# SiLU of q, k and v on ScalarE alone, with hand-written loads of its two activation table sets, in a gated delta rule layer

## The chip, the cores and the metric

The kernel runs on the 8 cores of one Trainium2 chip. Each core takes two of the 16 sequences and all heads and experts; the cores exchange nothing. The metric is the device time in microseconds of the slowest core, from the first to the last instruction and what lies around them.

## The reference

The input x is 16 sequences of 256 tokens of 256 values. After a layer norm there are two branches, whose results are added to x:

```python
q = silu(conv4(xn @ Wq)); k = silu(conv4(xn @ Wk)); v = silu(conv4(xn @ Wv))   # 16 heads of 128
g = exp(-softplus(xn @ Wfa @ Wfb + dt_bias) * exp(A_log))                      # a decay per token, head and channel
beta = sigmoid(xn @ Wb)
q = q * rsqrt(sum(q*q) + 1e-6) * 128**-0.5;  k = k * rsqrt(sum(k*k) + 1e-6)
S = S * g_t;  S = S + k_t (v_t - k_t S) beta_t;  o_t = q_t S                   # over the 256 tokens
out = (o * rsqrt(mean(o*o) + 1e-6) * norm_w * sigmoid(xn @ Wga @ Wgb)) @ Wo
ffn = (silu(xn @ t(Wup).T) * (xn @ t(Wgate).T)) @ t(Wdown).T                   # t: ternary weights
```

`conv4` is a causal convolution over four tokens with weights of each channel.

## The kernel before

**Tiles.** Channels of a head lie on the 128 partitions, the 512 tokens of the core's two sequences along a row, so q, k, v and the gate of a head are tiles of 128x512 in fp32. The recurrence is computed in chunks of 128 tokens. Within a chunk, products of scaled keys and queries are built by doubling levels (1, 2, 4, to 128): at each level VectorE scales one half of every block of KQ by the gate's decay (`up`, L1107), POOL the other half of KL (L1429), TensorE multiplies them (`level`, L419; `level64`, L427; `level128`, L435), and VectorE writes the result into the triangular matrices L and AQc (`masks`, L1123 and L1127). The triangular matrix is then inverted by doubling too: for each h TensorE forms M (`inv_m`, L444), ScalarE copies it out of PSUM (L823), TensorE multiplies it with the inverse so far (`inv_t`, L460, for h = 32 also L462), and VectorE adds the result to Tm and Tt (L1152, L1156). Solves, the output, its norm and its gate follow.

**The pipeline.** The work of a head is cut into stages, and a `step` of each engine's program takes head a at the level stage, head b = a - 1 at the inverse and the solve, head c = a + 1 at projection, convolution and gate, head d = a - 2 at the output's norm, and e = a + 2 at the split of its weights into a high and a low part. There are 16 steps, one to a head, after a start for the whole core and for head 0; the feed-forward branch lies in the start and in step 0. The order on each engine is the order of the text of the program. Engines wait for each other only by semaphores: `now(engine, u, ...)` waits for what unit u has done, `before` for the unit ahead of it (so that a buffer is free), `older` for the one before that.

**Order around the change.** ScalarE's `step` before: M of h = 2; the two reads of the gate's projection (L772, L773); the first tap of the convolution of k (`tap`, L767); M of 4; the gate's Exp and Ln (L778, L783); tap of q; M of 8; `tanh(a, "v")` (L796); the squares of the queries (L810); M of 16; `gate_out(c)`, the exponential (L789) that needs POOL's sum (`gate_sum`, L1434) and gives the decay G; `tanh(c, "k")`; the split's high part (L894); the output gate's tanh (L882); M of 32 (L823); `tanh(c, "q")`; tap of v; M of 64 and the copies of the inverse; the solves, level 128 and the norm of v; squares of the keys. VectorE computes SiLU from the tanh: with th = tanh(acc/2), `kq = (th + 1) * acc` (L1069), which is twice the SiLU. The factor 2 is taken out again by scaled constants: `QK_EPS` is 4e-6 in place of 1e-6, and `norms` writes `ssk4`, a quarter of the key's norm, for POOL's power of v (`nh`). VectorE's product for v stands behind `masks` of level 16 of its own step, those for k and q behind `masks` of level 32, ahead of `up(a, 64)`, which scales the last part of KQ that `level128` reads. TensorE reads k and q in `diagonal` (L389), in `level(c, 1)` and, through squares, in `key_norms`; it reads v in `v_turn` (L400).

TensorE's `step` has between the levels the projections of the next head (`proj`, L353 to L355), `gate2` (L522) behind the level-16 products, and then M of 32, level 32, the inverse products of 32, the last part of the projection of v, M of 64, level 64, the 64-block inverse (`inv_t64`, L479), level 128, the solves. POOL's `step` has its halves of the levels, `gate_sum(c)` behind level 8, and behind level 32 the split's low part (L1466), which reads ScalarE's high part; in step 0 the gate's sum stands behind the split.

ScalarE can evaluate only the functions of the table set that it has loaded. Before, no load is written in the program: the compiler places one ahead of each activation whose function isn't in the loaded set. This gives a load ahead of Ln (L783) and one ahead of the next tanh (L796) in every step.

Of the kernel before, what the change touches and what calls it, by code (L numbers as in the profile page):

```python
# [64 lines left out]
LN_EPS = 1e-5  # L65
QK_EPS = 4e-6
O_EPS = 1e-6
# [20 lines left out]
def build(nc, x_d, wh_d, wgb_d, sm_d, wfg_d, wb_d, wo_d, nw_d, wup_d, wgt_d, wdn_d, const_d, out_d):  # L88

    ctx = ExitStack()  # L90
    with ctx:
        def sb(name, shape, dt=F32):

            return ctx.enter_context(nc.sbuf_tensor(name, shape, dt))
# [41 lines left out]
        def free_slots(h0, n):  # L136
# [6 lines left out]
        acc = sb("acc", [P, 3, TOK])  # L143
        th = sb("th", [P, 3, TOK])
        kq = sb("kq", [P, 2, TOK])
# [17 lines left out]
        ssk = sb("ssk", [P, NC])  # L163
        ssk4 = sb("ssk4", [P, NC])
        rec = sb("rec", [P, NC])
# [40 lines left out]
                   "rb_mm", "gg_mm"],  # L206
            "ACT": ["tap_k", "tap_q", "tap_v", "g_read", "g_exp", "g_ln", "g_ready", "tanh_k", "tanh_q", "tanh_v",
                    "ksq_ok", "v_norm", "q64_ok", "aq_ok", "ax_ok",
                    "m2_ok", "m4_ok", "m8_ok", "m16_ok", "m32_ok", "m64_ok", "t64_ok", "u0_ok", "u1_ok", "osq_ok", "sg_ok",
                    "wh_hi"],  # L210
            "DVE": [f"cv{j}_{n}" for j in (1, 2, 3) for n in "kqv"]
# [53 lines left out]
        def before(eng, u, *names):  # L265

            for n in names:
                if u.n > 0:
                    eng.wait_ge(S[n], value(n, u.n - 1))
# [489 lines left out]
        def _(act):  # L759
            A = nc.scalar.activation  # L760

            def tap(u, n):

                i, c0 = {"k": (0, C_K), "q": (1, C_Q), "v": (2, C_V)}[n]
                now(act, u, "sm_ok", f"proj_{n}")
                before(act, u, f"silu_{n}")
                A(acc[:, i, :], conv_bank(u, i)[:, :], ACT.Copy, scale=sm[:, c0 + 3:c0 + 4]).then_inc(S[f"tap_{n}"], 1)  # L767
# [22 lines left out]

            def tanh(u, n):

                i = "kqv".index(n)
                now(act, u, f"cv3_{n}")
                before(act, u, f"silu_{n}")
                A(th[:, i, :], acc[:, i, :], ACT.Tanh, scale=0.5).then_inc(S[f"tanh_{n}"], 1)  # L796

# [98 lines left out]
            def step(a, b, c, d, e, p):  # L896

                if b:
                    inv_m(b, 2)
                if c:  # L900
                    gate_parts(c)
                spare(a.h, 2)
                if c:
                    tap(c, "k")
                if b:
                    inv_m(b, 4)
                if c and a.h > 0:
                    gate_exp(c)
                    gate_ln(c)
                spare(a.h, 4)  # L910
                if c:
                    tap(c, "q")
                if b:
                    inv_m(b, 8)
                tanh(a, "v")
                query_squares(a, p)
                spare(a.h, 8)
                if b:
                    inv_m(b, 16)
                if c and a.h > 0:  # L920
                    gate_out(c)
                spare(a.h, 16)
                if c:
                    tanh(c, "k")
                if e:
                    split(e, p)
                if b:
                    gate2(b)
                    inv_m(b, 32)
                if c:  # L930
                    tanh(c, "q")
                spare(a.h, 32)
                if c and a.h == 0:

                    gate_exp(c)
                    gate_ln(c)
                if c:
                    tap(c, "v")
                if c and a.h == 0:
                    gate_out(c)  # L940
                if b:
                    inv_m64(b)
                    whole_chunks(b)
                if b:
                    inv_t64(b)
                level64(a, p)
                queries(a, p)
                spare(a.h, 64)
                if b:
                    solve(b, 1 - p, 0)  # L950
                level128(a, p)
                v_norm(a, p)
                if b:
                    solve(b, 1 - p, 1)
                if c:
                    key_copies(c)
                if b:
                    out_sq(b)
# [44 lines left out]
            def first_head(gu, first):  # L1003
# [8 lines left out]
                gate_ln(first)  # L1012
                tanh(first, "k")
                gate_out(first)
                now(act, gu, "ga_mm")
                A(gaT[:, :], bM[:, :], ACT.Copy).then_inc(S["ga_ok"], 1)
                tap(first, "v")
                tanh(first, "q")
                split(Unit(1), 1)
# [5 lines left out]

            gu, first = whole, Unit(0)
            constant_wait(act)
            A(smalls[:, :, C_A], smalls[:, :, C_A], ACT.Exp).then_inc(S["decay_ok"], 1)
# [16 lines left out]
        def _(ve):  # L1045
# [11 lines left out]

            def silu(u, i):

                n = "kqv"[i]  # L1060
                now(ve, u, f"tanh_{n}")
                if i == 0:
                    before(ve, u, "diag_mm", "lv1_mm", "kl2", "ksq_ok", "kq1")
                elif i == 1:
                    before(ve, u, "diag_mm", "kq1")
                else:
                    before(ve, u, "vT_mm")
                dst = vv[:, :] if i == 2 else kq[:, i, :]
                STT(dst, th[:, i, :], 1.0, acc[:, i, :], ALU.add, ALU.mult).then_inc(S[f"silu_{n}"], 1)  # L1069

            def first(u):
# [10 lines left out]
            def norms(u, p):  # L1082

                now(ve, u, "ssk_mm")
                before(ve, u, "nh_ok")
                TS(ssk[:, :], first_columns(bY[:, NC * H:]), QK_EPS, None, ALU.add)
                TS(ssk4[:, :], first_columns(bY[:, NC * H:]), QK_EPS, 0.25, ALU.add, ALU.mult).then_inc(S["ssk_ok"], 1)
                now(ve, u, "ssk_ok")
# [96 lines left out]
            def step(a, b, c, d, e, p):  # L1185
# [3 lines left out]
                masks(a, p, 1)  # L1189
                fill = {2: ("", "k1"), 4: ("k2", "k3"), 8: ("", "q1"), 16: ("q2", "q3"), 32: ("", "01")}  # L1190

                def between(what):

                    if what == "01":
                        silu(c, 0)
                        silu(c, 1)
                    elif what:
                        conv(c, what[0], int(what[1]))

                for h in LEVELS[1:]:  # L1200
# [11 lines left out]
                    if h == 4 and a.h == 1:  # L1212
                        residual(1)
                    if h == 16:
                        silu(a, 2)
                    if c:
# [126 lines left out]
            def first_head(gu, u):  # L1343
# [7 lines left out]
                ternary(0, 1)  # L1351
                silu(u, 0)
                silu(u, 1)
                ternary(1, 0)
# [46 lines left out]
        def _(gp):  # L1401
# [39 lines left out]
            def norms(u):  # L1441

                now(gp, u, "ssk_ok")
                before(gp, u, "v_norm")
                GT(nh[:, :], ssk4[:, :], const(K_HALF, NC), ALU.pow).then_inc(S["nh_ok"], 1)

# [147 lines left out]
```

## Time and profile before

| what | value |
|---|---|
| median of 3 runs | 580.08 us (579.84 to 580.08) |
| span of the profiled execution, slowest core | 579.7 us (577.1 to 579.7 over the cores) |
| busy share of TensorE, weight loads, VectorE, ScalarE, POOL | 90%, 72%, 76%, 59%, 55% |
| mean granted clock of TensorE, slowest core | 0.976 |
| steps 1 to 14, start to start | 27.9 us (step 1), then 29.4 to 29.7 us |
| step 0 with the feed-forward branch | 51.3 us |

The time of the profiled execution itself is given by its span; the runs' median is 0.4 us above it. The profile is that of the slowest core. Times in the rows are microseconds from its first instruction, unless marked ns. PE is TensorE's matmuls, PEld its weight loads, DVE VectorE, ACT ScalarE, POOL GpSimd; an L with a number is a line of the kernel. In square brackets stands how long the engine was idle ahead of an instruction and what ended that.

### The profile page before, as it was taken

Reading aid. Unit: us, or ns where it says so; the run is one execution under the profiler, and the core shown is the slowest. Engines: PE = TensorE matmul, PEld = TensorE weight load, DVE = VectorE, ACT = ScalarE, POOL = GpSimd, SP = SyncE. Lnnn points to the kernel's source line nnn. Section 1 sums busy time; section 2 is a strip of 40 time slices with the busy share of each in tenths; the row PEclk is TensorE's granted clock in tenths of the full one; section 3 lists DMA queues with packets and bytes.
Section 4 is the critical chain, followed back from the end, with each engine's and each line's share of the span. In section 5 each row is a group of like instructions: output and inputs, shape, how many; then the busy total and the mean of one; then the engine's idle time right before and its main releaser. Section 6 shows DMA issues by size and latency. Waiting matters only on the chain.

```text
span 579.7 us, 17022 instructions; the slowest of 8 cores (577.1 to 579.7 us)
## 1 busy us (share of the span) xinstructions
PE 523.8 (90%) x6482; PEld 417.4 (72%) x6482; DVE 439.4 (76%) x949; ACT 341.8 (59%) x688; POOL 320.8 (55%) x438
## 2 busy tenths in 40 slices
PE   2778769999999999999989999999899999999996
PEld 1467658687877777777777777777777777877774
DVE  5997697979797979787878787888888888743212
ACT  3545474767675757575757676767666766614220
POOL 2058484666565757575757575757575757352101
PEclk9977798999999999999999999999999999999999
DMA  8710000100000000101010101010101000000001
GB/s 252 258 38 2 0 33 1 27 13 18 22 10 31 7 33 7 33 8 34 6 34 6 34 6 34 6 34 7 33 6 34 7 2 3 7 1 7 1 1 38
DMA packets 6416, 16.48 MB, mean 28 GB/s; under 512 B 960, under 2 KB 3136, under 8 KB 5824
## 3 DMA queue, kind: packets, MB, share of 16 engines
q1 hardware_dynamic: 6336, 15.39, 8.5%
q8 instruction: 53, 0.87, 0.6%
q14 instruction: 27, 0.22, 0.1%
HBM read 14.86 MB, written 0.52 MB: 27 GB/s over the span
## 4 chain that ended last, share of the span: by engine, by line
PE 53%; DVE 24%; issue 16%; DMA 2%; ACT 2%; POOL 1%; DVEq 1%; SPq 1%; POOLq 0%; ACTq 0%
PE bank L419 8%; DVE kq L1069 5%; PE bank L444 5%; PE bank L460 5%; PE bank L353 5%; DVE acc L1056 4%; PE bank L435 3%; DVE KQ L1107 3%; PE bank L354 3%; PE bank L355 3%; PE bank L528 3%; PE bank L682 2%; PE bank L535 2%; DMA slots<-wgt_dram 2%; PE bank L510 2%
## 5 line engine op out<-in xcount | busy, mean ns | idle before, releaser
L1421 POOL TENSOR_TENSOR G<-G 128x256 f32<-128x256 f32 (+2 forms) x96 | 59.5, 620 | 104.6 <-PE bank L419 70.8
L1056 DVE SCALAR_TENSOR_TENSOR acc<-bank,sm,acc 128x510 f32<-128x510 f32 x144 | 106.5, 740 | 6.3 <-ACT acc L767 5.0
L1107 DVE TENSOR_TENSOR KQ<-KQ,G 128x512 f32<-128x512 f32 (+1 forms) x112 | 76.7, 684 | 11.1 <-PE bank L419 8.2
L1429 POOL TENSOR_TENSOR KL<-KL,G 128x256 f32<-128x256 f32 x96 | 74.2, 772 | 10.7 <-PE bank L427 10.7
L767 ACT ACTIVATE acc<-bank,sm 128x512 f32<-128x512 f32 x48 | 33.0, 687 | 62.0 <-issue 50.3
L1439 POOL TENSOR_TENSOR osq<-osq,qsq 128x512 f32<-128x512 f32 x16 | 20.4, 1273 | 85.7 <-ACT osq L888 85.7
L444 PEld LDWEIGHTS bank<-Tm,L 64*64 64x64 f32 x1280 | 44.0, 134 | 32.4 <-issue 31.4
L419 PE MATMUL bank<-KQ,KL 128*64 128x64 f32 x1280 | 55.7, 230 | 7.7 <-DVE AQc L1113 4.9
L460 PE MATMUL bank<-M,Tt 64*64 64x64 f32 x1152 | 60.0, 224 | 0.0
L419 PEld LDWEIGHTS bank<-KQ,KL 128*64 128x64 f32 x1280 | 45.0, 139 | 19.8 <-issue 15.8
L444 PE MATMUL bank<-Tm,L 64*64 64x64 f32 x1280 | 54.5, 224 | 1.4 <-DVE Tm L1152 0.3
L823 ACT ACTIVATE M<-bank 128x256 f32<-128x256 f32 x80 | 30.3, 379 | 42.6 <-PE bank L444 42.6
L460 PEld LDWEIGHTS bank<-M,Tt 64*64 64x64 f32 x1152 | 47.1, 134 | 9.1 <-issue 3.7
L1152 DVE TENSOR_TENSOR Tm<-bank,Tm 128x128 f32<-128x128 f32 (+1 forms) x80 | 22.9, 286 | 36.3 <-PE bank L460 31.8
L353 PE MATMUL bank<-xh,whi 128*128 128x512 f32 x96 | 47.9, 499 | 1.4 <-DVE acc L1056 1.0
L1466 POOL TENSOR_TENSOR wlo<-wraw,whi 128x896 fp32r<-128x896 f32 x16 | 39.9, 2496 | 5.8 <-ACT whi L894 5.8
L1452 POOL TENSOR_TENSOR mb<-cst,b2n 128x128 f32<-128x128 f32 x96 | 38.2, 418 | 6.3 <-DVE b2n L1094 6.2
L1069 DVE SCALAR_TENSOR_TENSOR kq<-th,acc 128x512 f32<-128x512 f32 x32 | 40.5, 1305 | 0.0
L354 PE MATMUL bank<-xl,whi 128*128 128x512 f32 x96 | 38.5, 401 | 0.0
L796 ACT ACTIVATE th<-acc 128x512 f32<-128x512 f32 x48 | 30.1, 627 | 13.8 <-DVE acc L1056 13.6
L355 PE MATMUL bank<-xh,wlo 128*128 128x512 f32 x96 | 38.1, 397 | 0.0
L682 PE MATMUL bank<-wo,OG 128*128 128x256 f32 x128 | 34.8, 395 | 0.8 <-DVE OG L1183 0.8
(158 smaller groups left out, 1280.7 us busy)
## 6 DMA issues: line engine op xcount, KB each, us to landing
wraw<-wh_dram SPq DMA_DIRECT2D x16, 448.0 KB, 3.2
wo<-wo_dram SPq DMA_DIRECT2D x1, 2048.0 KB, 20.2
slots<-wup_dram SPq DMA_DIRECT2D x1, 1024.0 KB, 9.8
slots<-wgt_dram SPq DMA_DIRECT2D x1, 1024.0 KB, 12.8
slots<-wdn_dram SPq DMA_DIRECT2D x1, 1024.0 KB, 14.9
wgb<-wgb_dram SPq DMA_DIRECT2D x16, 64.0 KB, 1.8
xt<-x_dram SPq DMA_DIRECT2D x1, 512.0 KB, 3.7
out_dram<-xt SPq DMA_DIRECT2D x2, 256.0 KB, 2.0
```

Of the source, the lines that this page charges most:

```text
L353: mm(bnk[:, :], whi[p][:, cols], hi, start=first, stop=False)
L354: mm(bnk[:, :], whi[p][:, cols], lo, start=False, stop=False)
L355: return mm(bnk[:, :], wlo[p][:, cols], hi, start=False, stop=last)
L419: last = mm(bnk[rows, c * H:(c + 1) * H].rearrange("p (k n h) -> p k n h", k=2, h=h), left[:, t0:t0 + H], right, start=True, stop=True)
L444: last = mm(bM[rows, c * H:(c + 1) * H], L[p][rows, LEVELS.index(h), c, :], Tm[rows, c, :], start=True, stop=True)
L460: last = mm(bT[rows, c * H:(c + 1) * H], Tt[rows, c, :], M[rows, c, :], start=True, stop=True)
L682: last = mm(out_cols(out_bank, c), OG[:, u.h, c * P:(c + 1) * P], wo[:, u.h, :], start=(u.h == 0 and c % 2 == 0), stop=(u.h == HEADS - 1 a ...
L1056: STT(a, s, sm[:, c0 + 3 - j:c0 + 4 - j], a, ALU.mult, ALU.add).then_inc(S[f"cv{j}_{n}"], 1)
L1069: STT(dst, th[:, i, :], 1.0, acc[:, i, :], ALU.add, ALU.mult).then_inc(S[f"silu_{n}"], 1)
L1107: TT2(o, o, g, ALU.mult).then_inc(S[f"kq{2 * h}"], 1)
L1421: GT(G[2 * h][:, :].unsqueeze(2), g2[:, :, 0, :], g2[:, :, 1, :], ALU.mult)
L1429: GT(o, s, g, ALU.mult).then_inc(S[f"kl{2 * h}"], 1)
```

## The change

SiLU of q, k and v is one activation with the function Silu on ScalarE, which writes kq or vv; VectorE's products, the tile th and the semaphores tanh_k, tanh_q and tanh_v go. The result is now SiLU itself, not twice it, so `QK_EPS` is 1e-6 and `ssk4` is dropped. SiLU of v moves from behind M of 8 to behind `gate_out(c)`. Two table loads are written by hand: the set with Ln and Exp behind `gate_parts(c)` (in steps 2 to 14; once at the very start, once in step 0), and the set with Silu (and tanh) behind `gate_out(c)` (in the start and in steps 1 to 14). Hand-written loads take the place of all automatic ones.

```diff
-QK_EPS = 4e-6
+QK_EPS = 1e-6
...
-        th = sb("th", [P, 3, TOK])
-        ssk4 = sb("ssk4", [P, NC])
...
+            def log_tables():
+                nc.scalar.preload_act_table_set("natural_log_exp_and_others")
+            def silu_tables():
+                nc.scalar.preload_act_table_set("silu_and_others")
...
-            def tanh(u, n):
+            def silu(u, n):
                 i = "kqv".index(n)
                 now(act, u, f"cv3_{n}")
-                before(act, u, f"silu_{n}")
-                A(th[:, i, :], acc[:, i, :], ACT.Tanh, scale=0.5).then_inc(S[f"tanh_{n}"], 1)
+                if n == "k":
+                    before(act, u, "diag_mm", "lv1_mm", "kl2", "ksq_ok", "kq1")
+                elif n == "q":
+                    before(act, u, "diag_mm", "kq1")
+                else:
+                    before(act, u, "vT_mm")
+                dst = vv[:, :] if n == "v" else kq[:, i, :]
+                A(dst, acc[:, i, :], ACT.Silu).then_inc(S[f"silu_{n}"], 1)
...
                 if c:
                     gate_parts(c)
+                    if a.h > 1:
+                        log_tables()
...
                 if b:
                     inv_m(b, 8)
-                tanh(a, "v")
                 query_squares(a, p)
                 spare(a.h, 8)
                 if b:
                     inv_m(b, 16)
                 if c and a.h > 0:
                     gate_out(c)
+                    silu_tables()
+                silu(a, "v")
                 spare(a.h, 16)
                 if c:
-                    tanh(c, "k")
+                    silu(c, "k")
                 if e:
                     split(e, p)
                 if b:
                     gate2(b)
                     inv_m(b, 32)
                 if c:
-                    tanh(c, "q")
+                    silu(c, "q")
                 spare(a.h, 32)
                 if c and a.h == 0:
+                    log_tables()
                     gate_exp(c)
                     gate_ln(c)
...
                 gate_exp(first)
                 gate_ln(first)
-                tanh(first, "k")
-                gate_out(first)
                 now(act, gu, "ga_mm")
                 A(gaT[:, :], bM[:, :], ACT.Copy).then_inc(S["ga_ok"], 1)
+                gate_out(first)
+                silu_tables()
+                silu(first, "k")
                 tap(first, "v")
-                tanh(first, "q")
+                silu(first, "q")
...
             gu, first = whole, Unit(0)
+            log_tables()
             constant_wait(act)
...
-                STT(dst, th[:, i, :], 1.0, acc[:, i, :], ALU.add, ALU.mult).then_inc(S[f"silu_{n}"], 1)
...
-                TS(ssk[:, :], first_columns(bY[:, NC * H:]), QK_EPS, None, ALU.add)
-                TS(ssk4[:, :], first_columns(bY[:, NC * H:]), QK_EPS, 0.25, ALU.add, ALU.mult).then_inc(S["ssk_ok"], 1)
+                TS(ssk[:, :], first_columns(bY[:, NC * H:]), QK_EPS, None, ALU.add).then_inc(S["ssk_ok"], 1)
...
-                fill = {2: ("", "k1"), 4: ("k2", "k3"), 8: ("", "q1"), 16: ("q2", "q3"), 32: ("", "01")}
+                fill = {2: ("", "k1"), 4: ("k2", "k3"), 8: ("", "q1"), 16: ("q2", "q3"), 32: ("", "")}
...
-                    if h == 16:
-                        silu(a, 2)
...
-                silu(u, 0)
-                silu(u, 1)
...
-                GT(nh[:, :], ssk4[:, :], const(K_HALF, NC), ALU.pow).then_inc(S["nh_ok"], 1)
+                GT(nh[:, :], ssk[:, :], const(K_HALF, NC), ALU.pow).then_inc(S["nh_ok"], 1)
```

## Rows read from the trace of the kernel before

**Rows 1.** Busy time by stretch, heads 7 to 14: start:end, length, busy of each engine

```profile
301.00:507.00 206.00, 196.36 (x2681) 156.77 (x2681) 170.17 (x387) 138.55 (x279) 127.69 (x181) 1.00 0.05 16
```

**Rows 2.** Waits of TensorE over the run: us in total, times, longest

```profile
PE bank L435 <- DVE KQ L1107: 14.6, 14, 3.0
...
PE bank L419 <- DVE AQc L1113: 4.9, 13, 0.6
```

**Rows 3.** Timeline of TensorE, one step: start, length, instruction

```profile
280.39 0.69 PE L419 MATMUL bank<-KQ,KL 128*64 128x64 f32 x16
...
286.78 0.27 PE L460 MATMUL bank<-M,Tt 64*64 64x64 f32 x1
...
290.41 0.68 PE L479 MATMUL bank<-Tt,M 64*64 64x64 f32 x8
291.97 1.13 PE L435 MATMUL bank<-KQ,KL 128*128 128x256 f32 x4 [0.89 <-DVE KQ L1107]
```

**Rows 4.** Timeline of ScalarE, the same step

```profile
280.52 0.38 ACT L823 ACTIVATE M<-bank 128x256 f32<-128x256 f32 x1
280.92 1.28 ACT L796 ACT_TABLE_LOAD   x1
282.21 0.63 ACT L796 ACTIVATE th<-acc 128x512 f32<-128x512 f32 x1
...
283.27 0.36 ACT L823 ACTIVATE M<-bank 128x256 f32<-128x256 f32 x1
283.78 0.72 ACT L789 ACTIVATE G<-gbuf,sm 128x512 f32<-128x512 f32 x1
284.41 0.61 ACT L796 ACTIVATE th<-acc 128x512 f32<-128x512 f32 x1
284.93 0.93 ACT L894 ACTIVATE whi<-wraw 128x896 fp32r<-128x896 f32 x1
285.77 0.57 ACT L882 ACTIVATE sg<-bank 128x512 f32<-128x512 f32 x1
286.27 0.38 ACT L823 ACTIVATE M<-bank 128x256 f32<-128x256 f32 x1
```

**Rows 5.** Groups of instructions of ScalarE: busy us, mean ns, idle before

```profile
L783 ACT ACT_TABLE_LOAD x16 | 20.5, 1283 | 0.3
```

**Rows 6.** Timeline of VectorE, the first head and the same step

```profile
31.88 2.59 DVE L1302 TENSOR_SCALAR wup<-slots,wthr 128x1024 fp32r<-128x1024 f32 x1
...
288.99 2.59 DVE L1069 SCALAR_TENSOR_TENSOR kq<-th,acc 128x512 f32<-128x512 f32 x2
291.50 0.41 DVE L1107 TENSOR_TENSOR KQ<-KQ,G 128x256 f32<-128x256 f32 x1
```

**Rows 7.** Timeline of POOL, step 0 and the same step

```profile
84.23 0.85 POOL L1429 TENSOR_TENSOR KL<-KL,G 128x128 f32<-128x128 f32 x1
...
282.47 1.28 POOL L1434 TENSOR_TENSOR gbuf<-gbuf,grel 128x512 f32<-128x512 f32 x1
...
287.68 2.54 POOL L1466 TENSOR_TENSOR wlo<-wraw,whi 128x896 fp32r<-128x896 f32 x1
```

**Rows 8.** Timeline of TensorE, step 0

```profile
49.43 0.38 PE L655 MATMUL bank<-xh,wup 128*128 128x256 f32 x1 [1.74 <-DVE fu L1242]
...
64.64 1.12 PE L419 MATMUL bank<-KQ,KL 128*64 128x64 f32 x16
...
75.21 0.69 PE L419 MATMUL bank<-KQ,KL 128*64 128x64 f32 x16 [1.72 <-POOL KL L1429]
...
85.41 2.08 PE L435 MATMUL bank<-KQ,KL 128*128 128x256 f32 x4 [3.05 <-DVE KQ L1107]
```

**Rows 9.** Slices of 1 us in step 0; granted clock is third from the end

```profile
50.00:51.00 1.00, 1.00 (x7) 1.00 (x6) 0.00 (x0) 0.00 (x0) 0.88 (x2) 0.53 0.00 0
...
53.00:54.00 1.00, 1.00 (x11) 0.53 (x11) 0.38 (x2) 1.00 (x3) 0.15 (x1) 0.76 0.03 8
...
76.00:77.00 1.00, 1.00 (x10) 1.00 (x11) 1.00 (x2) 0.24 (x1) 1.00 (x2) 1.00 0.09 25
```

More of the change, by code:

```diff
@@ L206, in build @@
                    "rb_mm", "gg_mm"],
-            "ACT": ["tap_k", "tap_q", "tap_v", "g_read", "g_exp", "g_ln", "g_ready", "tanh_k", "tanh_q", "tanh_v",
+            "ACT": ["tap_k", "tap_q", "tap_v", "g_read", "g_exp", "g_ln", "g_ready", "silu_k", "silu_q", "silu_v",
                     "ksq_ok", "v_norm", "q64_ok", "aq_ok", "ax_ok",
@@ L211, in build @@
             "DVE": [f"cv{j}_{n}" for j in (1, 2, 3) for n in "kqv"]
[1 row of a table removed]
+                   + ["ssk_ok", "rec_ok", "b2_ok", "kq1", "kq2", "kq4", "kq8",
                       "kq16", "kq32", "kq64", "kq128", "ev0", "ev1", "ev2", "ev4", "ev8", "ev16", "ev32",
@@ L1056, in conv @@
                 STT(a, s, sm[:, c0 + 3 - j:c0 + 4 - j], a, ALU.mult, ALU.add).then_inc(S[f"cv{j}_{n}"], 1)
[L1058 to L1068, printed above, removed]
-                STT(dst, th[:, i, :], 1.0, acc[:, i, :], ALU.add, ALU.mult).then_inc(S[f"silu_{n}"], 1)
             def first(u):
@@ L1189, in step @@
                 masks(a, p, 1)
-                fill = {2: ("", "k1"), 4: ("k2", "k3"), 8: ("", "q1"), 16: ("q2", "q3"), 32: ("", "01")}
+                fill = {2: ("", "k1"), 4: ("k2", "k3"), 8: ("", "q1"), 16: ("q2", "q3"), 32: ("", "")}
                 def between(what):
[L1194 to L1197, printed above, removed]
+                    if what:
                         conv(c, what[0], int(what[1]))
```

1 row of the table PER_HEAD is left out of this document.

## The prediction

> **What bounds the kernel now.** I read the busy time by stretch first. Over seven heads TensorE is busy 95% of the time [rows 1], so it sets the pace, and only its idle gaps and its clock can be won or lost. Second, its waits over the whole run: apart from the start there are two steady ones [rows 2]. It waits 14 times, 14.6 us, ahead of the 128-level products (L435) for VectorE's last scaling of KQ; one of these is the 3.05 us of step 0 [rows 8], so the other 13 are 0.89 us each [rows 3]. It waits 13 times, 4.9 us, ahead of the level-2 products for AQc. Third, I followed one step (a head, 29.4 us) in order of time on each engine, to see what stands close behind TensorE without making it wait yet. That is ScalarE: from 280.52 to 286.65 it works without a pause, and the M copy of level 32 ends at 286.65, while TensorE starts the products that read it (L460 and L462 for h = 32) at 286.78, straight behind the work before [rows 3, 4]. So the slack of ScalarE there is 0.13 us, of which a part is the signal's way. POOL's sum of the gate ends at 282.47 + 1.28 = 283.75 [rows 7], and the exponential that needs it starts at 283.78 [rows 4].
>
> **What VectorE loses.** One product for v and two for k and q per head. The two of k and q stand directly ahead of the scaling of KQ at 291.50 that releases L435, 2.59 us for both [rows 6], twice what the product of v takes, while POOL's split of the weights runs 287.68 to 290.22 [rows 7] beside them. Without them that scaling starts when the 64-level products are in, and these end where the next products (L479) start, at 290.41 [rows 3]. Then L435 is released by the scaling of 0.41 us (290.5 to 290.9) or by POOL's of 0.47 beside it, and by L479 itself, done near 291.0. So it starts at about 291.1 in place of 291.97: **0.87 us a head** is won, not the 3.2 us that VectorE sheds. What is late next is L479 and POOL. The small instruction dropped from the norms (ssk4) is 0.08 us from start to start ahead of AQc, on the second steady wait: **0.08 us a head**.
>
> **What ScalarE gets.** The number of its activations stays: three SiLU for three tanh. Every activation over 128x512 in SBUF without a pointer operand takes 0.61 to 0.63 us here, whichever the function [rows 4]; no row shows SiLU, so I bound it by 0.6 and 0.72 (the exponential with a pointer scale) and take 0.63, the row of the same shape. The table loads fall from 33, 16 of them ahead of Ln [rows 5], to 30; they stay two per head. What changes is **where the second one stands**. Before, it and tanh of v lie at 280.92 and 282.21, in a stretch in which ScalarE would wait for TensorE's level-16 products in any case: the next M copy starts at 283.27, when these are in. After, both come behind the exponential, which can't come earlier, since POOL's sum stands behind POOL's level 8 and that behind TensorE's. The order from there, with steps from start to start in [rows 4]: exponential 283.78 to 284.50; table load 1.28 and 0.02 around it, 285.80; SiLU of v 0.53, 286.33; SiLU of k 0.52, 286.85; split 0.84, 287.69; sigmoid's tanh 0.50, 288.19; M copy 0.38, 288.57. It ended at 286.65 before. TensorE is idle from 286.78 to about 288.65: **1.87 us a head lost**. The first load, moved to the front of the step, lies where ScalarE waits for the projection of k with more time than a load takes, and costs nothing; if that wait were gone, it would cost its 1.28.
>
> What is queued behind: on TensorE everything, since it runs in order; on VectorE the updates of Tm and Tt; on ScalarE SiLU of q, which now ends near 289.1 and is read some 4 us later by the diagonal products. The split's high part ends 1.9 us later, at 287.8, and POOL, which took it at 287.68 only because of its own level 32, starts 0.1 later; its result is read at 296. SP's loads of weights follow that by the same 0.1. vv, written near 286.9, is read after L435. None of this is on the path. The 0.87 us is still won after the stall, as it hangs on VectorE's order alone.
>
> **The sum without the clock.** Per step 1.87 - 0.87 - 0.08 = +0.92. Thirteen steps (heads 1 to 13) have all of it: +12.0. In step 14 there is no split (0.84 less), so +0.1. Step 15 and the tail lack the SiLU of a next head: 0. In the start and step 0 VectorE is the bound, and there the change gains. The two products of the first head go (some 0.6 us each), and the threshold work behind them, 2.59 us at 31.88 beside POOL's split [rows 6], now starts before the split, but its twin behind it meets it in its place: I take -1.4, between -1.2 and -3. In step 0, L435 waits 3.05 us until 85.41; VectorE would be ready at 82.5, but POOL's own scaling ends at 84.23 + 0.85 = 85.08 behind the gate's sum [rows 7, 8], or some 0.6 earlier if VectorE doesn't disturb it: -1.0, between -0.3 and -2. Together: 12.0 + 0.1 - 2.4 = +9.7.
>
> **The clock.** In the steady part the granted clock is 1.00 (2.4 GHz) and the longest steady gap 0.89 us. The stall makes a gap of 1.87. Two gaps of nearly that length are in step 0 [rows 8]: after the one of 1.74 us that ended at 49.43 the clock fell to 0.50 (1.2 GHz) at about 50.06 and came back at about 53.5 [rows 9]; after the one of 1.72 us that ended at 75.21 it stayed at 1.00 [rows 9]. So a fall happens in some of the heads. One of two did it, and the new stall is longer than either: I take somewhat more than half, 8 of 13, between 0 and 13. The price of one: 16 level products take 1.12 us at 1.2 GHz [rows 8] and 0.69 at 2.4 [rows 3], so 3.4 us at the low level cost 3.4 x (1 - 0.69/1.12) = 1.3 us. That is +10.4.
>
> The span of the profiled execution is 579.7 us and the median of the runs 580.08, 0.4 above. 579.7 + 9.7 + 10.4 + 0.4 = **600.2, I say 600 us**.
>
> **A rule against the trace.** In this trace a table load takes 1.28 us, starts 0.02 us after the activation before it ends, and the activation behind it starts 0.01 us after [rows 4]. The Trainium skill ("ScalarE: Activation LUTs", What ACT_TABLE_LOAD costs) charges a drain of about 1.38 us besides the 1.28 for every switch of set. By that rule the sum would be another 13 x 1.38 = 17.9 us longer, 618 us. The trace does not bear it out for the automatic loads.
>
> **The rivals.**
> (a) Stall, but the clock holds, as after the gap of 1.72 us: 580.1 + 9.7 = 590. For it: no fall anywhere in the steady part, other than in the first 93 us. Against: the other gap, which is of the same length, did it.
> (b) Faster: ScalarE is not late. Its place is the M copy of level 32; the price is the stall itself. It decides if the copy comes by 286.8 + 0.9, which gives no change within the steps, and wholly if it comes by 286.8: then 13 x 0.95 + 0.9 + 2.4 = 15.7 is won, 564.4 us. For it: VectorE is 76% busy and sheds 3.2 us per head, ScalarE is at 59%, and POOL's operations beside VectorE's get shorter (up to 0.5 us of the one ahead of the sum). Against: 1.87 us are needed, and the order on ScalarE is fixed by the program.
> (c) A hand-written load costs twice an automatic one, as it isn't placed by the same program: 1.28 more [rows 5] in 13 heads is 16.6, and with TensorE idle for 3.15 us the clock falls in the other five heads too, 6.5: 600 + 16.6 + 6.5 = 623. No row shows it. (The page named above, whose drain would cost about as much, speaks for it.)
> (d) The change does not do what it says: SiLU as one activation is slower than the functions shown. By 0.1 us each, two of them ahead of the copy, 0.2 x 13 = 2.6 us more, inside the range; far more is not to be seen in any row.
> (e) Stall and gain cancel: 580.
>
> **How the numbers follow.** Stall with falls of the clock 0.51, stall without (a) 0.27, (b) 0.11, (c) 0.05, (d) with a large price 0.03, (e) 0.03. The likeliest gives 600. The range takes in (a) with 2.4 us more gain at the start than taken, less 2 for a shorter POOL, 585, and up to 13 falls with a 0.2 us longer stall in each, 612. A difference under 0.2% (1.2 us) can't be told from none here. Faster 0.11, same 0.03, slower 0.86.
>
> **What would show it.** In the profile after: in each step TensorE idle for 1.7 to 2.0 us ahead of L460 or its like for h = 32, released by ScalarE's M copy; the idle time ahead of L435 gone except in step 0; ScalarE's second load between the gate's exponential and SiLU of v; SiLU at 0.63 us; steps of 30.3 us with the clock at 1.00, and of 31.6 where it fell; low clock in the row of 40 slices in the steady part. The forecast is wrong if the M copy ends less than 1 us after the product ahead of it on TensorE, if the steps are under 29.4 us, or if the second load doesn't take 1.3 us from end to start of its neighbours.

## The result, and the profile after

The changed kernel takes 610.01 us (median), the kernel before 579.96 beside it: a ratio of 1.051, 95% interval 1.0492 to 1.0527. It is slower. Some executions fall into a second, slower state, with a lower granted clock on one die or both (622.39 us was one of the changed kernel), and the ratios compare only the others. The profiled execution took 610.1 us; its slowest core spans 607.9 us, at a mean granted clock of 0.952 (596.4 to 607.9 us over the cores, and the shortest has 0.971).

TensorE's waits over the run, in us in total, times, and the longest:

```profile
PE bank L458 <- issue: 24.3, 15, 1.8
...
PE bank L417 <- DVE AQc L1117: 4.4, 13, 0.4
PE bank L433 <- issue: 2.4, 11, 0.2
...
PE bank L433 <- DVE KQ L1111: 1.5, 1, 1.5
```

The first row is new. Ahead of the inverse products (L458 is L460 of before) TensorE stands idle 15 times for 24.3 us: 1.8 us in each of steps 1 to 13 (in one of them 1.55 and 0.2 apart) and 1.0 us in step 14. "issue" only says that the profile ties no single releaser to it; the timelines below do. The 14.6 us ahead of the 128-level products [rows 2] are now 0.2 us in most steps (11 times, 2.4 us in all) and 1.5 us in step 0. The wait for AQc has hardly moved: 4.4 us after 4.9.

One step of the changed kernel on ScalarE, in order of time, against [rows 4]:

```profile
318.94 1.28 ACT L762 ACT_TABLE_LOAD   x1
321.49 0.69 ACT L773 ACTIVATE acc<-bank,sm 128x512 f32<-128x512 f32 x1 [1.27 <-issue]
...
329.30 0.38 ACT L835 ACTIVATE M<-bank 128x256 f32<-128x256 f32 x1 [1.82 <-PE bank L442]
329.85 0.72 ACT L795 ACTIVATE G<-gbuf,sm 128x512 f32<-128x512 f32 x1 [0.16 <-POOL gbuf L1431]
330.58 1.28 ACT L766 ACT_TABLE_LOAD   x1
331.88 0.63 ACT L808 ACTIVATE vv<-acc 128x512 f32<-128x512 f32 x1
332.41 0.61 ACT L808 ACTIVATE kq<-acc 128x512 f32<-128x512 f32 x1
332.94 0.93 ACT L906 ACTIVATE whi<-wraw 128x896 fp32r<-128x896 f32 x1
333.77 0.58 ACT L894 ACTIVATE sg<-bank 128x512 f32<-128x512 f32 x1
334.25 0.37 ACT L835 ACTIVATE M<-bank 128x256 f32<-128x256 f32 x1
```

The first load (318.94) stands in idle time, as 1.27 us of it are left ahead of the tap of k. The second (330.58) follows the exponential, then come SiLU of v, SiLU of k, the split, the sigmoid's tanh, and the M copy of 32 at 334.25, which ends at 334.62. SiLU takes 0.61 to 0.63 us, a load 1.28 us. On TensorE, the same step, against [rows 3]:

```profile
332.22 0.69 PE L417 MATMUL bank<-KQ,KL 128*64 128x64 f32 x16
334.73 0.24 PE L458 MATMUL bank<-M,Tt 64*64 64x64 f32 x1 [1.82 <-issue]
...
338.29 0.68 PE L477 MATMUL bank<-Tt,M 64*64 64x64 f32 x8
339.18 1.10 PE L433 MATMUL bank<-KQ,KL 128*128 128x256 f32 x4 [0.22 <-issue]
```

The level-32 products are done near 332.9; the inverse products wait 1.82 us, until 334.73, 0.1 us after that copy. Level 128 starts 0.89 us after the 64-block inverse ahead of it starts (338.29), where it was 1.56 us before. VectorE and POOL at these places:

```profile
338.39 0.43 DVE L1111 TENSOR_TENSOR KQ<-KQ,G 128x256 f32<-128x256 f32 x1 [1.62 <-PE bank L425]
...
347.68 0.33 DVE L1097 TENSOR_TENSOR b<-beta,rec 128x4 f32<-128x4 f32 x1
...
348.00 0.41 DVE L1117 TENSOR_TENSOR AQc<-bank,cst 128x256 f32<-128x256 f32 x1
```

```profile
338.44 0.64 POOL L1426 TENSOR_TENSOR KL<-KL,G 128x128 f32<-128x128 f32 x1 [2.10 <-PE bank L425]
...
346.71 1.28 POOL L1436 TENSOR_TENSOR osq<-osq,qsq 128x512 f32<-128x512 f32 x1 [3.80 <-ACT osq L900]
```

VectorE's scaling of KQ starts at 338.39 and is done at 338.82; POOL's half of KL starts beside it and is done only at 339.08, after 0.64 us, and level 128 starts at 339.18. So POOL is what level 128 waits for now. And b2 (347.68) takes 0.33 us and ends at 348.01, with POOL's squares of the output (346.71 + 1.28 = 347.99): the instruction that was dropped ahead of it shortened nothing, since the next one ends with POOL's in any case. From VectorE's product ahead of the norms to AQc it is 1.33 us here (346.67 to 348.00) and 1.34 us before (329.16 to 330.50).

Busy time by stretch: a step in which the clock fell, two slices of 2 us out of it, and the next step (the granted clock is third from the end):

```profile
252.36:287.16 34.80, 32.56 (x384) 25.98 (x383) 21.41 (x52) 19.76 (x41) 18.74 (x27) 0.85 0.05 17
...
270.00:272.00 2.00, 2.00 (x21) 1.78 (x21) 0.57 (x3) 0.00 (x0) 1.06 (x1) 0.50 0.00 0
...
278.00:280.00 2.00, 2.00 (x11) 1.71 (x9) 0.92 (x1) 0.74 (x3) 0.83 (x1) 0.64 0.03 8
...
287.16:317.65 30.49, 28.03 (x384) 22.37 (x383) 21.42 (x52) 19.76 (x40) 18.79 (x27) 1.00 0.06 19
```

The step of 252.36 took 34.80 us, the next 30.49, with the same 384 matmuls. The clock was at 0.50 from 269.2 to 279.4, that is 10.2 us, beginning in the gap. This core has four such stretches of 10.2 us in the steady part, the other cores one or two of that length (and two cores a shorter one). Steps without one take 30.5 us against 29.4 before.

### The profile page after: what moved, and what is told of

Read it like the earlier page. It is cut to its first block, busy times and chain, and to the rows that moved or that the text cites. A ratio compares the mean times of both kernels' runs of the same rounds, so it can differ in the third digit from the quotient of the medians.

```text
span 607.9 us, 16910 instructions; the slowest of 8 cores (596.4 to 607.9 us)
## 1 busy us (share of the span) xinstructions
PE 538.4 (89%) x6482; PEld 428.9 (71%) x6482; DVE 391.9 (64%) x885; ACT 335.6 (55%) x685; POOL 322.9 (53%) x438
## 4 chain that ended last, share of the span: by engine, by line
PE 71%; issue 14%; DVE 8%; DMA 3%; ACT 2%; POOL 1%; SPq 1%; POOLq 0%; DVEq 0%; ACTq 0%
PE bank L417 9%; PE bank L458 7%; PE bank L442 6%; PE bank L351 6%; PE bank L353 4%; PE bank L352 3%; PE bank L433 3%; PE bank L425 3%; PE bank L520 3%; DMA slots<-wdn_dram 3%; PE bank L526 3%; PE bank L680 2%; PE bank L533 2%; PE bank L460 2%; PE bank L468 2%
## 5 line engine op out<-in xcount | busy, mean ns | idle before, releaser
L1418 POOL TENSOR_TENSOR G<-G 128x256 f32<-128x256 f32 (+2 forms) x96 | 66.1, 688 | 97.1 <-PE bank L417 71.2
L1111 DVE TENSOR_TENSOR KQ<-KQ,G 128x512 f32<-128x512 f32 (+1 forms) x112 | 74.7, 667 | 43.8 <-PE bank L425 35.6
L1426 POOL TENSOR_TENSOR KL<-KL,G 128x256 f32<-128x256 f32 x96 | 75.9, 791 | 44.7 <-PE bank L425 44.7
L458 PE MATMUL bank<-M,Tt 64*64 64x64 f32 x1152 | 62.0, 226 | 24.3 <-issue 24.3
L458 PEld LDWEIGHTS bank<-M,Tt 64*64 64x64 f32 x1152 | 48.9, 136 | 34.0 <-issue 29.7
L1156 DVE TENSOR_TENSOR Tm<-bank,Tm 128x128 f32<-128x128 f32 (+1 forms) x80 | 23.0, 287 | 69.3 <-PE bank L460 37.5
L351 PE MATMUL bank<-xh,whi 128*128 128x512 f32 x96 | 49.7, 517 | 0.2 <-DVE acc L1074 0.2
L353 PE MATMUL bank<-xh,wlo 128*128 128x512 f32 x96 | 39.6, 413 | 0.0
L1463 POOL TENSOR_TENSOR wlo<-wraw,whi 128x896 fp32r<-128x896 f32 x16 | 33.6, 2102 | 6.7 <-ACT whi L906 6.7
L1080 DVE TENSOR_TENSOR KQ<-kq,G 128x1024 f32<-128x1024 f32 x16 | 19.9, 1246 | 23.5 <-PE bank L433 23.5
L887 ACT ACTIVATE U<-bank,b 128x128 f32<-128x128 f32 x64 | 20.1, 364 | 23.1 <-PE bank L500 14.4
## 6 DMA issues: line engine op xcount, KB each, us to landing
slots<-wup_dram SPq DMA_DIRECT2D x1, 1024.0 KB, 10.2
```

Of the source, the lines that this page charges most:

```text
L351: mm(bnk[:, :], whi[p][:, cols], hi, start=first, stop=False)
L353: return mm(bnk[:, :], wlo[p][:, cols], hi, start=False, stop=last)
L458: last = mm(bT[rows, c * H:(c + 1) * H], Tt[rows, c, :], M[rows, c, :], start=True, stop=True)
L1111: TT2(o, o, g, ALU.mult).then_inc(S[f"kq{2 * h}"], 1)
L1418: GT(G[2 * h][:, :].unsqueeze(2), g2[:, :, 0, :], g2[:, :, 1, :], ALU.mult)
L1426: GT(o, s, g, ALU.mult).then_inc(S[f"kl{2 * h}"], 1)
```

## The experiments

Steps below are read from start to start on the slowest core (the first read of the gate's projection on ScalarE). Each kernel was compared with the kernel before on the same chip.

### Filling the gap with work that changes nothing

```diff
 def level(u, h):
-                for c, t0, rows in chunk_halves():
+                for _ in range(3 if h == 32 and 0 < u.h < HEADS - 1 else 1):
+                    for c, t0, rows in chunk_halves():
...
```

> The changed kernel, with TensorE computing the level-32 products three times over in heads 1 to 14 (the same result; VectorE and POOL get the signal after the third). That fills 1.2 of the 1.82 us in which TensorE stands idle ahead of the inverse products of 32, and lengthens nothing that ScalarE does. Theory A (ScalarE's late copy makes the gap, and the gap makes the clock fall three or four times for 10.2 us, some 4.3 us each): the wait is still there, 0.6 us long, the clock stays at 1.00 after the start, no step is longer than 30.6 us, and the time is 591 to 594 us. Theory B (the falls have another cause, such as the chip's load or ScalarE's loads): they stay, 3 or 4 of them on the slowest core, and the time stays at 608 to 612 us. Theory C (the signal after the third product delays VectorE and with it the path): 14 x up to 1.2 us more than A.

Measured: 593.32 us, ratio 1.0229 (1.0212 to 1.0246). The wait is still there, shorter:

```profile
PE bank L459 <- issue: 11.2, 14, 0.9
```

Steps are 30.5 us, as in the changed kernel's steps at full clock, and no core has a fall between the start and the tail. TensorE does more work, ScalarE the same, and 16.7 us of the 30 are gone. So the fall of the clock is the gap's doing, and the 13.6 us left are the stall itself, now half filled. This is theory A, though the gap left was 0.9 us, not 0.6.

### The load issued twice

```diff
                     gate_out(c)
                     silu_tables()
+                    silu_tables()
```

> The changed kernel with the load of the set with Silu issued twice in a row in every step. It prices one load where it stands. Theory A (a hand-written load costs 1.28 us and lies fully on the path): the idle time of TensorE ahead of the inverse products of 32 goes from 1.82 to 3.1 us, a step from 30.5 to 31.8 us where the clock holds, 13 x 1.29 = 17 us in all, and the longer gap makes the clock fall more often: 627 to 650 us. Theory B (a load drains the engine too): 2.7 us more for each, the gap 4.5 us, 645 to 680 us. Theory C (a second load of a set that is in place is free): as the changed kernel, 610 us.

Measured: 609.67 us, ratio 1.0507 (1.0488 to 1.0526), the time of the changed kernel. It tells nothing of the price:

```profile
L766 ACT ACT_TABLE_LOAD x15 | 19.2, 1283 | 0.3
```

There are 15 loads at this line, as in the changed kernel: the second call, for a set already in place, left no load in the trace. The price needed another kernel (below).

### SiLU of v behind the M copy of 32

```diff
                     gate_out(c)
                     silu_tables()
-                silu(a, "v")
...
                     inv_m(b, 32)
+                silu(a, "v")
                 if c:
                     silu(c, "q")
```

> The changed kernel with SiLU of v moved behind the M copy of level 32 on ScalarE; the load stays where it is. Theory A (each instruction between the gate's exponential and that copy costs its length on the path): the idle time of TensorE goes from 1.82 to 1.29 us, a step from 30.5 to 30.0 us, 13 x 0.53 = 7 us less without the clock. If a gap of 1.3 us makes no fall of the clock, the 17 us of the falls on the slowest core go too and the time is 584 to 588 us; if it still makes some, 588 to 603 us. Theory B (the copy is late for another reason, such as POOL's sum alone): the gap stays at 1.8 us and the time at 610 us.

Measured: 587.39 us, ratio 1.0124 (1.0106 to 1.0141).

```profile
PE bank L458 <- issue: 17.0, 15, 1.3
```

The gap is 1.3 us, 0.5 less, and steps are 30.0 us. Of the eight cores two still have a fall (one each, of 10.2 and 3.4 us), against two to four on every core of the changed kernel. One activation moved gives 22.6 us. Some 13 x 0.5 = 6.5 is its own length, 12.9 is three falls fewer on the slowest core, which had one here, and 3 is that core's earlier start (step 1 begins at 90.1 us in place of 93.1). The time lies in the range given for no falls at all, as one fall is only 4.4 us.

### Split and M copy ahead of the load

```diff
                 if c and a.h > 0:
                     gate_out(c)
+                if b and e:
+                    split(e, p)
+                if b:
+                    inv_m(b, 32)
+                if c and a.h > 0:
                     silu_tables()
                 silu(a, "v")
...
                 if c:
                     silu(c, "k")
-                if e:
+                if e and not b:
                     split(e, p)
                 if b:
                     gate2(b)
-                    inv_m(b, 32)
```

> The changed kernel with the split and the M copy of level 32 ahead of the second load, and SiLU of v and k, the output gate's tanh and SiLU of q behind it. Theory A (the changed kernel is slow only because the load stands ahead of that copy): no idle time ahead of the inverse products of 32; the load's 1.28 us now press on the tap of v and the M copy of 64, some 0.6 us late for the 64-block inverse, so a step is 29.0 to 29.4 us, the clock holds, and the time is 572 to 580 us. Theory B (SiLU on ScalarE in itself, or its loads anywhere, cost the time): 590 us or more.

Measured: 576.86 us, ratio 0.9942 (0.9924 to 0.996), 0.6% under the kernel before. The gap has gone to the 64-block inverse, where the M copy of 64 is late behind load and activations:

```profile
PE bank L477 <- issue: 10.7, 14, 0.8
```

Steps are 29.2 to 29.5 us, the clock holds. SiLU on ScalarE and hand-written loads are therefore not slow in themselves; only their place was.

### POOL's sum of the gate earlier, ScalarE as it was

```diff
-                up(a, 8)
                 if c and a.h > 0:
                     gate_sum(c)
+                up(a, 8)
```

> The changed kernel with POOL's sum of the gate ahead of its level 8 instead of behind it (heads 1 to 14). POOL is idle there for 2.4 us, so the sum is ready some 3 us earlier and delays nothing. ScalarE's order is kept, so its exponential now waits only for the M copy of level 16 ahead of it. Theory A (ScalarE's order of work ahead of the M copy of 32 is the wait, and the sum only hides it by 0.15 us): the gap goes from 1.82 to about 1.65 us, a step from 30.5 to 30.35 us, and the time is 603 to 608 us, down to 592 if the clock no longer falls. Theory B (the sum on POOL is what makes the copy late): the gap closes by 1.3 us or more and the time is under 590 us.

Measured: 613.48 us, ratio 1.0569 (1.0531 to 1.0608).

```profile
PE bank L458 <- issue: 21.1, 15, 1.6
```

The gap is 1.55 us, near theory A's 1.65, and a step at full clock is 30.25 us; the sum on POOL alone is not the wait. But the time did not fall as had been forecast, 603 to 608 us: the clock fell in 4 or 5 heads of each core, every second step in places, more often than with the longer gap. How often it falls is not simply a matter of the gap's length.

### Sum, exponential and load earlier

```diff
                     gate_ln(c)
+                query_squares(a, p)
...
                     inv_m(b, 8)
-                query_squares(a, p)
-                spare(a.h, 8)
-                if b:
-                    inv_m(b, 16)
                 if c and a.h > 0:
                     gate_out(c)
                     silu_tables()
+                spare(a.h, 8)
+                if b:
+                    inv_m(b, 16)
                 silu(a, "v")
```

with POOL's sum early, as in the kernel above.

> The changed kernel with POOL's sum ahead of its level 8, and on ScalarE the gate's exponential and the second load behind the M copy of level 8, where ScalarE waits for TensorE, with the squares of the queries another step forward and SiLU of v behind the M copy of 16. Theory A (load and exponential then lie in idle time, and all that is left of the change is what VectorE sheds): no gap ahead of the inverse products of 32, none or 0.2 us ahead of level 128, a step of 28.7 us, no fall of the clock after the start, and 565 to 571 us, faster than both kernels. Theory B (something else bounds a step near 29.2 us, as in the kernel with the M copy first): 574 to 578 us.

Measured: 568.04 us, ratio 0.9801 (0.9786 to 0.9815): the fastest, 2.0% under the kernel before. ScalarE, one step of it:

```profile
243.28 0.37 ACT L835 ACTIVATE M<-bank 128x256 f32<-128x256 f32 x1
243.55 0.72 ACT L795 ACTIVATE G<-gbuf,sm 128x512 f32<-128x512 f32 x1
244.28 1.28 ACT L766 ACT_TABLE_LOAD   x1
246.00 0.38 ACT L835 ACTIVATE M<-bank 128x256 f32<-128x256 f32 x1 [0.43 <-PE bank L442]
...
248.27 0.60 ACT L894 ACTIVATE sg<-bank 128x512 f32<-128x512 f32 x1
249.02 0.38 ACT L835 ACTIVATE M<-bank 128x256 f32<-128x256 f32 x1 [0.16 <-PE bank L442]
```

Exponential and load now lie where ScalarE waited for the level-16 products, and 0.43 us of that wait are left ahead of the copy at 246.00. The M copy of 32 (249.02) waits for TensorE, not TensorE for it. TensorE's waits:

```profile
PE bank L417 <- DVE AQc L1117: 4.5, 13, 0.5
PE bank L433 <- issue: 3.3, 15, 0.2
```

Only 0.2 us ahead of level 128 and the wait for AQc are left, steps are 28.6 us, and no core has a fall between the start and the tail.

### The price of a switch

```diff
                     gate_out(c)
                     silu_tables()
+                    log_tables()
+                    silu_tables()
```

> The changed kernel with three loads in place of one behind the exponential, of the set with Silu, of the set with Ln and again of the one with Silu: two more real switches of set in 14 heads. Theory A (a hand-written load costs 1.28 us and no drain): the gap goes from 1.82 to 4.4 us, 13 x 2.57 = 33 us more in the steps, and the clock falls in most heads: 630 to 680 us, with single steps of 33.1 us where it holds. Theory B (1.4 us of drain with each): gap 7.1 us, 36 us more still.

Measured: 691.15 us, ratio 1.1924 (1.1904 to 1.1943), a little over theory A's range. ScalarE and TensorE:

```profile
177.09 0.72 ACT L795 ACTIVATE G<-gbuf,sm 128x512 f32<-128x512 f32 x1
177.83 1.28 ACT L766 ACT_TABLE_LOAD   x1
179.11 1.28 ACT L762 ACT_TABLE_LOAD   x1
180.40 1.28 ACT L766 ACT_TABLE_LOAD   x1
181.70 0.63 ACT L808 ACTIVATE vv<-acc 128x512 f32<-128x512 f32 x1
```

```profile
PE bank L458 <- issue: 60.3, 14, 4.4
```

Each load takes 1.28 us and the next instruction starts at most 0.02 us after it. From the start of the first load to SiLU of v it is 3.87 us, where one load took 1.30, so two more switches cost 2.57 us, and the gap is 4.4 us. So there is no drain beside the 1.28. The time is more than 680 us because the clock falls in every head of the slowest core, for 10.2 or 13.7 us: steps are 37.5 us, that is 33.1 and another 4.4. Gap and falls, not a drain, account for it.

### The place alone, in the kernel before

```diff
-                tanh(a, "v")
                 query_squares(a, p)
                 spare(a.h, 8)
                 if b:
                     inv_m(b, 16)
                 if c and a.h > 0:
                     gate_out(c)
+                tanh(a, "v")
```

> The kernel before, with one thing alone: tanh of v stands behind the gate's exponential instead of behind the M copy of 8, as SiLU of v does in the changed kernel; VectorE keeps all its products and the loads stay automatic. The second load is then placed ahead of the exponential. Theory A (the place of the load and of the activation makes the slowdown, not SiLU and not the writing by hand): a gap of 1.6 to 1.8 us ahead of the inverse products of 32. VectorE has that time to spare, and its two products no longer meet POOL's split, so the 0.89 us ahead of level 128 shrink to 0.2 as well: a step of 30.2 to 30.5 us, 591 us without falls of the clock and up to 610 with them. Theory B (VectorE still bounds level 128): steps of 31.1 us, 602 to 620 us. Theory C (the slowdown came from SiLU or the hand-written loads): 580 us.

Measured: 614.88 us, ratio 1.0621 (1.0585 to 1.0657).

```profile
PE bank L460 <- issue: 20.8, 14, 1.5
...
PE bank L435 <- issue: 2.2, 10, 0.2
```

```profile
330.80 0.38 ACT L823 ACTIVATE M<-bank 128x256 f32<-128x256 f32 x1 [1.82 <-PE bank L444]
331.20 1.28 ACT L789 ACT_TABLE_LOAD   x1
332.50 0.72 ACT L789 ACTIVATE G<-gbuf,sm 128x512 f32<-128x512 f32 x1
```

The automatic load has moved with the tanh: it now stands behind the M copy of 16, ahead of the exponential (L789). The gap of 1.5 us is there without SiLU and without a hand-written load. The wait ahead of level 128 has shrunk to 0.2 us although VectorE does all its products, since the stall gives it the time for them: they take 0.68 us each here, behind POOL's split and not beside it. Steps at full clock are 30.2 us; the clock fell six times on the slowest core, five times for 10.2 us. The time is 5 us above what theory A allowed, by the number of falls; its steps are those of A, and its gap is just under A's 1.6 us. One instruction moved in the text, and the load that moves with it, makes the whole slowdown.

### The faster order, with tanh and VectorE's products

```diff
                     gate_ln(c)
+                query_squares(a, p)
...
                     inv_m(b, 8)
-                tanh(a, "v")
-                query_squares(a, p)
-                spare(a.h, 8)
-                if b:
-                    inv_m(b, 16)
                 if c and a.h > 0:
                     gate_out(c)
+                spare(a.h, 8)
+                if b:
+                    inv_m(b, 16)
+                tanh(a, "v")
...
-                up(a, 8)
                 if c and a.h > 0:
                     gate_sum(c)
+                up(a, 8)
```

> The kernel before (tanh and VectorE's products, automatic loads) with the order of the fastest kernel so far: POOL's sum ahead of its level 8, the gate's exponential behind the M copy of 8, tanh of v behind the M copy of 16, the squares of the queries ahead of the tap of q. It tells whether the gain of that kernel is the reordering alone or needs SiLU on ScalarE. Theory A (what is won is VectorE's time ahead of level 128): the 0.89 us ahead of level 128 stay, a step stays at 29.4 us, 578 to 582 us. Theory B (the order alone brings the gain): steps of 28.7 us and 567 to 571 us.

Measured: 584.54 us against 589.02 for the kernel before on that chip, with runs of either from 579 to 590. The two lowest of this kernel, 579.57 and 579.62 us, lie beside those of the kernel before, 579.23 and 582.23, and not at theory B's 567 to 571. The profile shows why:

```profile
PE bank L435 <- DVE KQ L1107: 14.4, 14, 2.9
```

The 0.89 us ahead of level 128 are all there, steps are 29.4 us, and the slowest core spans 577.8 us. The order alone wins nothing in a step; it needs VectorE's relief.

### The shorter gap, filled

To the kernel with POOL's sum early:

```diff
-                for c, t0, rows in chunk_halves():
+                for _ in range(2 if h == 32 and 0 < u.h < HEADS - 1 else 1):
+                    for c, t0, rows in chunk_halves():
...
```

> The kernel with POOL's sum early, in which the clock fell in 3 to 5 heads of a core although the gap is only 1.55 us, with the level-32 products computed twice in heads 1 to 14. That leaves a gap of some 0.95 us and steps of the same length, 30.25 us. Theory A (the falls come from the length of the gap alone): none after the start, and 587 to 591 us. Theory B (the falls come from the length of the step, at which each gap meets the same moment of something periodic): they stay, and the time is 600 to 615 us.

Measured: 590.0 us, ratio 1.0157 (1.0094 to 1.022).

```profile
PE bank L459 <- issue: 14.4, 15, 1.1
```

The gap is 1.1 us, steps are 30.33 us, of nearly the length at which the clock fell every second head, and it falls on no core between the start and the tail. So the gap is needed for a fall, whatever the step's length. Which of the heads with a gap of 1.3 to 1.8 us have one stays open, but they come at regular distances: on six of the eight cores of the changed kernel the last two falls begin 157 us apart, five steps, and with the gap of 1.55 us those of the slowest core 65 or 96 us apart, two or three steps.

## Why the prediction came out as it did

**Direction and mechanism.** The stall was predicted at 1.87 us in each step, ahead of the inverse products of 32, behind ScalarE's M copy, with level 128's wait gone. Measured: 1.82 us at that place, the copy 4.77 us after the start of the exponential (334.62 - 329.85; 4.79 predicted). That its place on ScalarE makes it is shown from both sides: by the one move in the kernel before, and by the two orders that take it away and are faster than before.

**The sum.** The slowest core before was core 0, after it was core 5. Their spans differ by these terms, in us:

| term | predicted | measured |
|---|---|---|
| start and step 0 | -2.4 | -3.5 |
| steps 1 to 13 with the clock at 1.00 | +12.0 | +13.4 |
| step 14 and the tail | +0.1 | +1.1 |
| falls of the clock | +10.4 | +17.2 |
| around the span | 0.4 | 2.2 |

With 579.7 for the span before, these give 600.2 and 610.1.

**What was won.** Of 0.87 us ahead of level 128 only 0.67 came (1.56 - 0.89). The term took POOL's half at 0.47 us, from the step that it read, where that half ran beside VectorE's product for q. Beside VectorE's scaling it takes 0.64 us, and that is what level 128 waits for. The kernel before shows both, the second in its step 14, where POOL has no split, VectorE is done with its products early, and 0.22 us of the wait are left all the same:

```profile
290.56 0.47 POOL L1429 TENSOR_TENSOR KL<-KL,G 128x128 f32<-128x128 f32 x1 [0.34 <-PE bank L427]
...
495.32 1.28 DVE L1069 SCALAR_TENSOR_TENSOR kq<-th,acc 128x512 f32<-128x512 f32 x2
...
496.89 0.65 POOL L1429 TENSOR_TENSOR KL<-KL,G 128x128 f32<-128x128 f32 x1 [2.83 <-PE bank L427]
...
497.64 1.10 PE L435 MATMUL bank<-KQ,KL 128*128 128x256 f32 x4 [0.22 <-issue]
```

The 0.08 us of the small instruction was nothing: b2 behind it ends with POOL's 1.28 us on the squares, in the profile of the changed kernel. This one is read from the trace and was not tried. So a step is +1.13 us where it was 29.4, not +0.92; step 1 is only +0.7. In step 14 the stall is 1.0 us, as the missing split makes it, but the 0.87 set against it could not be won: that step waited only 0.22 us ahead of level 128 before. And the prediction said that the gain "hangs on VectorE's order alone". Beside the stall it doesn't: in the kernel before with tanh of v late, VectorE keeps its products and the same wait is gone. Its steps at full clock are even 0.3 us shorter than those of the changed kernel (30.2 after 30.5). What VectorE sheds pays only in the orders without that stall.

**The start.** Step 1 begins 2.1 us earlier than before on the mean of the eight cores (92.6 us after 94.8), near the 2.4 predicted, and between 0.7 us (core 5) and 4.4 us (core 0) on single ones; the falls of the clock in the start differ from core to core. The 3.5 us of the table is the step from one slowest core to another.

**The clock.** The step that failed in size is the clock term: "8 of 13" falls of 3.4 us at 1.3 us each, 10.4 us. The slowest core had four falls, each of 10.2 us at half clock, and each cost 4.3 us (34.80 - 30.49), 17 us in all. Frequency was taken twice too high, the length three times too short: the row that it was priced from was one stretch in step 0, though the start and step 0 of the same core have three stretches of 6.8 us (from 29.6, 60.3 and 84.2). That the two errors partly cancel, and the time lies in the range, is luck: eight falls at the measured price would have made the forecast 624 us. The terms named for the upper end of the range give 609.3 and not 612 (580.1 + 9.7 + 13 x 1.3 + 13 x 0.2), so the measured 610.0 lies just beyond them. The mechanism itself is shown by the two filled kernels, in which the falls vanish and the stall stays, and by the two faster orders, in which they vanish with this gap and no work is added.

**Around the span.** 607.9 less 17.2 is 590.7 us of span, against 589.4 predicted without the clock. A further 1.8 us is what lies around the span in the changed kernel's profiled execution (610.1 against 607.9), where 0.4 was assumed; 0.4 was the median of the runs less the span of the profiled one. In a later execution of the kernel before it was 1.8 as well (579.56 us, and 577.8 on the slowest core).

**The rule on drains.** Two more switches cost 2.57 us, 1.29 each. The Trainium skill ("ScalarE: Activation LUTs", What ACT_TABLE_LOAD costs) has 1.28 us for the load, which the runs bear out, and a drain of 1.38 us more, which they do not. The rival built on a dearer hand-written load is out.

**The rival of a faster kernel** had its condition stated as the copy coming by 286.8. The kernel with the load in idle time meets that by another order of work and took 568 us, near the 564 worked out for it; of the difference, 0.2 us a head is what POOL keeps.

## What to carry to other kernels

Moving work from a busy engine to an idle one pays only if the idle time of the receiver lies where the work is put. ScalarE had 41% of its span free, and one load and one activation cost 1.8 us a step because they stood between a late input and the copy that the bottleneck waits for; put into the wait ahead of that input, they were free. On TensorE a gap costs more than its length, as the clock may fall with it: here the stall of 1.8 us, less what was won behind it, was 13 us over 13 steps, and the clock another 17.

## What the runs showed of the hardware

- After a gap of 1.3 to 1.8 us in each step the granted clock fell to half in some steps only and mostly stayed there for 10.2 us, though TensorE was busy all through the slices shown. With gaps of 1.1 us and less it never fell in the steady part; with 4.4 us it fell in every head.
- The number of falls per core was not ordered by the gap: 4 to 6 with 1.55 us, 2 to 4 with 1.82, at most 1 with 1.3.
- VectorE's products for k and q took 2.59 us for two beside POOL's split [rows 6], and 1.28 us for two in step 14 of the same kernel, where there is no split.
- POOL's 128x128 product for level 128 took 0.47 us beside VectorE's product for q and 0.64 beside VectorE's scaling. No row shows it alone, and what makes the difference stays open.
- A table load took 1.28 us wherever it stood, automatic or written by hand, and an activation that was ready behind it started within 0.02 us.
